# The chunk state of a gated linear attention: one fp32 matmul replaced by three fp32r passes of high and low parts

## What was changed

The keys are kept as a high part `knh` (ScalarE's rounding copy of the transposed keys in PSUM) and a low part `knl` (VectorE's difference), 32 times each. The weighted values get a high part `vsh` on ScalarE and a low part `vsl` on GpSimd, 112 times each. The chunk state becomes three fp32r matmuls of these and waits for `vsh` and `vsl`. `weighted_hi` stands on ScalarE behind the decay exponentials of the next step and ahead of the sigmoid; `weighted_lo` stands on GpSimd behind the mask and the decayed queries of the next step; `keys_lo` stands on VectorE in steps 2 and 6 between the state update and the decayed scores.

```diff
-        kn = [sb(f"kn{i}", UNIT) for i in range(2)]
+        knh = [sb(f"knh{i}", UNIT, F32R) for i in range(2)]
+        knl = [sb(f"knl{i}", UNIT, F32R) for i in range(2)]
+        vsh = sb("vsh", 512, F32R)
+        vsl = sb("vsl", 512, F32R)
...
             def values(u, usb, n):
...
-                pe.wait_ge(a_kn, after(u))
+                pe.wait_ge(a_knh, after(u)); pe.wait_ge(v_knl, after(u))
...
             def chunk_state(k, s, u):
                 if s % CU == 0:
-                    pe.wait_ge(a_kn, after(u))
-                pe.wait_ge(v_vs, after(k)); pe.wait_ge(v_st, after(k - 1))
-                mm(pC[:, :], chunk(kn, s), vs[:, :], True, True).then_inc(pe_cs, 1)
+                    pe.wait_ge(a_knh, after(u)); pe.wait_ge(v_knl, after(u))
+                pe.wait_ge(a_vsh, after(k)); pe.wait_ge(g_vsl, after(k)); pe.wait_ge(v_st, after(k - 1))
+                mm3(pC[:, :], chunk(knh, s), chunk(knl, s), vsh[:, :], vsl[:, :], True, True).then_inc(pe_cs, 1)
...
             def keys(u, usb, k):
                 act.wait_ge(pe_kt, after(u))
                 act.wait_ge(pe_cs, after(k))
-                f(kn[usb][:, :], pK[:, :], ACT.Copy).then_inc(a_kn, 1)
+                f(knh[usb][:, :], pK[:, :], ACT.Copy).then_inc(a_knh, 1)
+
+            def weighted_hi(k):
+                act.wait_ge(v_vs, after(k)); act.wait_ge(pe_cs, after(k - 1))
+                f(vsh[:, :], vs[:, :], ACT.Copy).then_inc(a_vsh, 1)
...
                     if nxt:
                         next_decay(t + 1, s + 1, T, b, g)
+                    if s < KEPT:
+                        weighted_hi(K + s)
                     if ahead:
                         gate_sigmoid(t + CU)
...
             def weighted_values(k, s, u):
-                dve.wait_ge(pe_cs, after(k - 1))
+                dve.wait_ge(g_vsl, after(k - 1))
...
+            def keys_lo(u, usb, k):
+                dve.wait_ge(a_knh, after(u)); dve.wait_ge(pe_cs, after(k))
+                minus(knl[usb][:, :], pK[:, :], knh[usb][:, :]).then_inc(v_knl, 1)
...
+                    if look and h == 2:
+                        keys_lo(U + s // CU + 1, usb, K - 1 if s < CU else K + CU - 1)
...
+            def weighted_lo(k):
+                pool.wait_ge(a_vsh, after(k)); pool.wait_ge(pe_cs, after(k - 1))
+                tt(vsl[:, :], vs[:, :], vsh[:, :].bitcast(F32), ALU.subtract).then_inc(g_vsl, 1)
...
                     if nxt:
                         mask(t + 1, s + 1, T)
                         q_decayed(t + 1, (s + 1) % CH)
+                    if s < KEPT:
+                        weighted_lo(K + s)
```

More of the change, by code:

```diff
@@ L216, in build @@
             sem("pe_" + n) for n in pe_names]
-        act_names = ("w_hi", "expg", "decay", "ysq", "ysq_hi", "vT", "v32", "kn", "ln_ss", "rms", "y_hi",
+        act_names = ("w_hi", "expg", "decay", "ysq", "ysq_hi", "vT", "v32", "kn_hi", "vs_hi", "ln_ss", "rms", "y_hi",
                      "exp_gate", "ln_gate", "sigm")
-        (a_wh, a_eg, a_dec, a_y2, a_y2h, a_vT, a_v, a_kn, a_ln, a_r, a_yh, a_e, a_u, a_sg) = act_sems = [
+        (a_wh, a_eg, a_dec, a_y2, a_y2h, a_vT, a_v, a_knh, a_vsh, a_ln, a_r, a_yh, a_e, a_u, a_sg) = act_sems = [
             sem("act_" + n) for n in act_names]
         dve_names = ("scal", "negg", "s_decayed", "weighted", "rope", "w_lo", "acc", "krope", "state",
-                     "ysq_lo", "ygated", "gclamp")
-        (v_scal, v_neg, v_sf, v_vs, v_rope, v_wl, v_acc, v_kr, v_st, v_y2l, v_yg, v_gc) = dve_sems = [
+                     "ysq_lo", "ygated", "gclamp", "kn_lo")
+        (v_scal, v_neg, v_sf, v_vs, v_rope, v_wl, v_acc, v_kr, v_st, v_y2l, v_yg, v_gc, v_knl) = dve_sems = [
             sem("dve_" + n) for n in dve_names]
-        pool_names = ("mask", "qsum", "ksum", "q_decayed", "gated_rms", "y_lo", "silu")
-        (g_mask, g_q, g_k, g_qe, g_t, g_yl, g_silu) = pool_sems = [sem("pool_" + n) for n in pool_names]
+        pool_names = ("mask", "qsum", "ksum", "q_decayed", "gated_rms", "y_lo", "silu", "vs_lo")
+        (g_mask, g_q, g_k, g_qe, g_t, g_yl, g_silu, g_vsl) = pool_sems = [sem("pool_" + n) for n in pool_names]
         ln_stat, ln_mv, ln_lnv, ln_rstd, ln_xn, ln_tr, ln_xh, ln_xl = [
@@ L1290, in _ @@
                     w_lo(base + m_, m_ % RING, k)
+                keys_lo(b * UNITS, 0, b * STATES - 1)
                 gate_clamp(P0 + 1)
@@ L1357, in steps @@
                 T = b * STEPS + g * CH
+                K = b * STATES + g * KEPT
                 U = b * UNITS + g * 2
```

## The program it belongs to

```python
q = (hidden_states @ Wq.T).reshape(B, L, H, D)            # B 2, L 1024, H 32, D 128
k = (hidden_states @ Wk.T).reshape(B, L, KVH, D)          # KVH 8, repeated over the heads of its group
v = (hidden_states @ Wv.T).reshape(B, L, KVH, D)
q, k = _apply_rope(q, cos, sin), _apply_rope(k, cos, sin)
dt = jax.nn.softplus(hidden_states @ Win.T + dt_bias)
xc = chunked(v * dt[..., None])
G = jnp.cumsum(chunked(dt * A), axis=-1)
scores = jnp.einsum('bhnid,bhnjd->bhnij', qc, kc)
y_intra = jnp.einsum('bhnij,bhnjd->bhnid', scores * decay, xc)
k_dec = kc * jnp.exp(Glast - G)[..., None]
cstates = jnp.einsum('bhnjd,bhnje->bhnde', k_dec, xc)     # the chunk states
# prev: running sum of decayed chunk states
y_inter = jnp.einsum('bhnid,bhnde->bhnie', qc * jnp.exp(G)[..., None], prev)
y = rms_norm(y_intra + y_inter) * gnorm_w * silu(hidden_states @ Wg.T)
return y.reshape(B, L, H * D) @ Wo.T
# the caller: x + (this) * silu(a small LoRA layer)
```

## The kernel as it stood

| | before |
|---|---|
| measured time | 2063.05 us |
| the profiled execution's own time / its span | 2059.93 / 2058.1 us |
| granted TensorE clock, mean | 0.982 |
| PE busy | 1891.1 us, 92% of the span |
| DVE busy | 1316.1 us, 64% |
| ACT busy | 1082.7 us, 53% |
| POOL busy | 1092.2 us, 53% |
| PE idle before the attention matmul, for DVE's gated `yw` | 60.1 us, 40 times |
| PE idle before the sums of squares, for DVE's `sl` | 22.5 us, 22 times |

### Profiler output for the unedited kernel

How to read it: one execution, slowest core, us unless ns; L and a number is a source line. 1 busy time by engine, 2 the same in 40 slices (tenths; PEclk the granted TensorE clock), 3 DMA queues, 4 the chain that set the end, 5 groups by cost and what they waited for, 6 DMA issues and landing times. The chain is left out here.

```text
span 2058.1 us, 28538 instructions
## 1 busy us (share of the span) xinstructions
PE 1891.1 (92%) x8076; PEld 1413.2 (69%) x8076; DVE 1316.1 (64%) x2458; ACT 1082.7 (53%) x2134; POOL 1092.2 (53%) x850
## 2 busy tenths in 40 slices
PE   5899999999999999999668899999999999999995
PEld 4667777777777777776456677777777777777763
DVE  4557666666666666666655566666666666676665
ACT  4445655555555555545344555565555555555542
POOL 1246555555555555565512555556556555555554
PEclk9999999999999999999879999999999999999998
DMA  4211121201111111110342211112111211111103
GB/s 162 82 57 47 52 62 36 66 33 64 36 63 44 60 47 51 56 41 21 131 142 75 62 47 52 57 45 62 42 56 31 76 36 61 46 51 56 41 22 121
DMA packets 67786, 123.03 MB, mean 60 GB/s; under 512 B 8640, under 2 KB 9664, under 8 KB 67712
## 3 DMA queue, kind: packets, MB, share of 16 engines
q1 hardware_dynamic: 66144, 116.93, 17.9%
q0 software_dynamic: 1568, 5.24, 0.7%
HBM read 113.49 MB, written 8.65 MB: 59 GB/s over the span
## 5 line engine op out<-in xcount | busy, mean ns | idle before, releaser
L1337 POOL TENSOR_TENSOR yw<-yw,s 128x512 f32<-128x512 f32 x128 | 164.7, 1287 | 548.4 <-ACT yw L735 548.4
L735 ACT ACTIVATE dec<-dec,ahead 128x128 f32<-128x128 f32 x512 | 163.9, 391 | 230.2 <-POOL dec L1317 230.2
L1323 POOL TENSOR_TENSOR q<-tq,tr 128x512 f32<-128x512 f32 x128 | 220.6, 1724 | 85.3 <-DVE tr L1026 80.7
L436 PE MATMUL pQ<-xh,wh 128*128 128x512 f32 x512 | 250.4, 489 | 0.0
L735 ACT ACTIVATE yw<-pY 128x512 f32<-128x512 f32 x128 | 76.7, 600 | 307.7 <-PE pY L436 283.1
L992 DVE TENSOR_TENSOR wl<-raw,wh 128x512 fp32r<-128x512 f32 x168 | 118.4, 739 | 180.8 <-ACT wh L735 180.5
L436 PE MATMUL pO<-wh,yh 128*128 128x512 f32 x512 | 205.6, 401 | 11.9 <-POOL yl L1342 11.1
L1342 POOL TENSOR_TENSOR yl<-yw,yh 128x512 fp32r<-128x512 f32 x128 | 165.8, 1295 | 93.9 <-ACT yh L735 93.9
L436 PE MATMUL pG<-xh,wh 128*128 128x512 f32 x512 | 215.3, 420 | 0.0
L436 PE MATMUL pO<-wl,yh 128*128 128x512 f32 x512 | 204.2, 399 | 0.0
L436 PE MATMUL pO<-wh,yl 128*128 128x512 f32 x512 | 204.1, 399 | 0.0
(11 more groups left out here) (192 smaller groups left out, 4304.7 us busy)
## 6 DMA issues: line engine op xcount, KB each, us to landing
raw<-wstream SPq DMA_DIRECT2D x224, 256.0 KB, 2.8
gb<-decay_rows SPq DMA_DIRECT2D x128, 256.0 KB, 3.3
acc<-x SPq DMA_DIRECT2D x16, 256.0 KB, 7.4
q<-gate_layer SPq DMA_DIRECT2D x16, 256.0 KB, 4.2
s<-x SPq DMA_DIRECT2D x16, 256.0 KB, 4.4
out<-q POOLq DMA_DIRECT2D x16, 256.0 KB, 2.7
s<-lora_a SPq DMA_DIRECT2D x2, 1024.0 KB, 10.6
q<-lora_b SPq DMA_DIRECT2D x2, 1024.0 KB, 13.2
```

The source lines that it names most:

```text
L436: return nc.tensor.matmul(o, l, r, start=start, stop=stop)
L735: return nc.scalar.activation(o, i, func, **kw)
L1323: tt(q_v[:, par, h, :], tq[:, :], tr[:, :], ALU.add).then_inc(g_q, 1)
L1337: tt(heads(yw[:, :]), heads(yw[:, :]), chunk_of(s_v, s), ALU.mult).then_inc(g_t, 1)
```

## Expected

TensorE, busy 92% of the span, was taken as the bound. Waits for `vsl`, less swallowed waits and spared passes, gave some 7 us a group, 115 over 16, less about 20: plus 95 us, 2158 us, range 2110 to 2195.

## Measured

New time over old: 1.0931, so slower.

The changed kernel takes 2253.35 us (median of 4 runs, 2250.3 to 2260.89) against 2062.43 us, a ratio of 1.0931 with a 95% interval of 1.0898 to 1.0963: 191 us slower. The range on record ended at 2195 us.

The account below looks back on a forecast made before the run.

Parts of the forecast that it names:

- the late operand: Ahead of the chunk state: `vsl` ready about 1.95 us after the decay exponentials end, so PE, running in order, really waits.
- TensorE bounds the steps: Whole kernel: TensorE busy 92% of the span, hardly waiting in the steps, so what it is given or spared counts in full.
- the passes spare it little: Chunk state: three fp32r passes take 0.69 us against 0.85 us in fp32; 0.16 us x 112 = 18 us spared.
- The sum: Per group: 1.9 + 4.0 + 3.3, less 2.4, plus 1.5, less 1.1, some 7 us; 16 groups 115, less about 20.
- The waits by step: PE waiting for `vsl`: step 0 1.9 us, step 1 4.3, step 3 nothing, step 4 0.3, step 5 about 3.0, step 6 up to 1.5.
- The lag of 1.95 us behind the exponentials: `vsl` after the decay exponentials: ScalarE rounds `vs` in 0.63 us, then GpSimd subtracts in 1.30 us.
- the swallowed waits: Waits for the gated `yw` behind steps 1 and 5, about 1.2 us each, swallowed by the new stalls: 2.4 us less a group.
- the last groups: Groups that look ahead in half their steps: about 20 us taken off the 115 us for 16 groups.
- The keys' low part: Steps 2 and 6: `keys_lo` puts VectorE behind ScalarE's key copy, perhaps 1 us each.

## Afterwards

### Why the prediction was right in sign and too small by half

The prediction said 2158 us, 95 us more than before. Measured were 2253.35 us against 2062.43, 191 us more (ratio 1.0931, interval 1.0898 to 1.0963). The main cause is the late operand: TensorE works through a fixed list and waits for the low part of the weighted values, 173.3 us ahead of the chunk states, where before it didn't wait there. With the same work and only the two roundings of the values made earlier, the wait was 3.2 us and the kernel took 2158.33 us, 95 us less; with the low part of the keys moved too it took 2097.6 us. That the first of these is also the predicted time is chance: it is another kernel.

- **TensorE bounds the steps, and the passes spare it little: right for the changed kernel.** The sum had 0.16 us for each of 112 chunk states, 18 us. With late roundings and one fp32 matmul in place of the three passes the kernel took 2275.25 us, 22 us more. The Trainium skill, FP8 and Floating Point Precision, TensorE Precision Notes, says that true FP32 takes four passes through the array. This trace agrees: the fp32 chunk state held TensorE for 0.85 us, 0.21 for each of four, and an fp32r pass 0.23. Where the roundings were early, the spared time didn't show (2158.33 us with three passes, 2159.22 with one fp32 matmul): it is there up to the steps in which TensorE waits for nothing and lost up to steps 2 and 6, where it waits for the gated values.
- **The waits by step: right in four of five.** Forecast were 1.9, 4.3, 3.0 and close to nothing for steps 0, 1, 5 and 6; the trace has 2.01, 4.15, 2.83 and 0.15 us. The lag of 1.95 us behind the exponentials was 1.87 (1035.89 to 1037.76). For step 4 the sum had 0.3 and the trace 1.21 us: the exponentials themselves end later there, 11.46 us behind the chunk state of step 3 and not 10.61, as GpSimd's mask ahead of them comes later and took 1.09 us and not 0.64.
- **What failed first: a wait was priced at its own length.** The prediction took what TensorE does behind a wait at the old speed. The granted clock behind the wait of step 5 was 0.55, near the lower of its two levels (1.2 GHz where 2.4 is the full one), and equal passes stood 0.43 us apart and not 0.23. That stretch of 3.8 us loses 3.8 x 0.45 = 1.7 us, and a like one follows step 1. Over the run the clock fell from 0.982 to 0.947, which withholds 120 us of the span where it had been 37. With the long waits filled by passes whose result is thrown away, 672 of them, the clock returned to 0.982 and the kernel took 2217.38 us, 36 us less than without them: 36 of the 96 us that the prediction missed. The Trainium skill, TensorE: Matmul & The Clock Gate, What's actually happening, says that the reduced clock is the default state and that activity releases it; that run agrees.
- **What failed second: the swallowed waits, right as waits, not as time.** The wait for the gated values fell from 60.1 to 17.4 us, as forecast, and 2.4 us a group were taken off for it, half behind step 1 and half behind step 5. With the clock full the mean distance up to step 2 did shrink, from 14.67 to 13.22 us, but that up to step 6 grew, from 14.01 to 14.21: TensorE came to step 6 early and waited 1.44 us for the low part. In the changed kernel slow passes fill these stretches instead, and the distances are 15.30 and 14.41 us.
- **What failed third: the last groups and the starts.** About 20 us were taken off for groups that look ahead in half their steps. In the traces the chunk states of steps 4 to 6 of such a group grew by 3.0 us together, and those of the others by 4.5, so it was about 3 us for both batches. The sum had nothing for the start of a batch: the first chunk state came at 138.76 us and not at 131.41, with 3.13 us of waiting for the low part right ahead of it, and the distance from the last chunk state of one batch to the first of the next grew by 8.4 us.
- **The keys' low part: over-priced in this kernel, under-priced as a cause.** About 1 us each in steps 2 and 6 was forecast. Moved alone it gave 7 us by the medians (2245.9 us), which is not clear of noise, because the wait for the low part of the values stood behind it. Moved with the values' roundings early it gave 61 us, again with the clock: with the roundings early and the keys left in place, TensorE waited 2.81 us for the gated values and went on at 0.43 us a pass.
- **The sum.** It had 7.2 us for a group; by the terms as they were worked out (4.3 us for step 1, and 1 us for each of two delays by the keys) it would be 8.0. The traces have 12.0 on average, 9.0 of them with the clock full. In the profiled executions, 201 us apart, the distances outside the last steps and the starts make 179 us, steps 4 to 6 of the last groups 6, the first start 7 and the border of the batches 8.

### What to carry to other kernels

A cheaper matmul form pays only if its operands are ready when the fixed order of the engines reaches it: compare the end of the last new rounding with the start of the matmul in the old trace, step by step. Price a wait of some microseconds on a busy TensorE as the wait and a possible slow stretch behind it; here 173 us of waits came with 83 us more of withheld clock, of which the kernel felt 36. Take a wait that is swallowed as time gained only if no other late result sets the same distance. When one delay is taken away, look for a second one behind it: here moving the second alone gave no more than 7 us, and 61 us once the first was gone.

### What the runs showed of the hardware that was not expected

TensorE's clock fell behind short waits: after 2.83 us of idle time, with TensorE busy for nearly 15 us before, passes stood 0.43 us apart for about 3 us. The length of the wait alone doesn't tell. In the changed kernel TensorE waits 2.00 to 2.05 us ahead of the chunk state of step 0 in 14 of the 16 groups, at the same place of the same list. In eight of them the passes behind it stood 0.23 us apart, as behind 1017.60, and the next chunk state came 20.2 to 20.4 us later; in the other six they stood 0.43 us apart, as here, and it came 21.8 to 22.0 us later.

```profile
266.12 0.49 PE L439 MATMUL pC<-vsh,knh 128*128 128x512 f32 x1 [2.01 <-POOL vsl L1362]
...
267.20 0.63 PE L439 MATMUL pK<-xh,wh 128*128 128x512 f32 x1
267.62 0.63 PE L439 MATMUL pK<-xl,wh 128*128 128x512 f32 x1
```

A longer wait can be harmless too: with the roundings made early, one of 3.20 us ahead of the attention was followed by full speed (granted clock 1.00 from 747.34 to 763.29), and one of 3.21 us at the same place one group later was not (0.90 from 865.10 to 882.67). What decides between the two isn't shown.

Work that is thrown away paid: 672 passes, about 672 x 0.23 = 155 us of TensorE, made the kernel 36 us faster. The clock was worth less to the kernel (36 us) than it took from TensorE (83 us), as another engine's result set part of the same stretches.
